# Attention as one stream of 128 heads, with operands laid out through DRAM and the projections in pieces between score tiles

**Trace summary.** How to read it: one execution, slowest core, us unless ns; L and a number is a source line. 1 busy time by engine, 2 the same in 40 slices (tenths; PEclk the granted TensorE clock), 3 DMA queues, 4 the chain that set the end, 5 groups by cost and what they waited for, 6 DMA issues and landing times. The chain is left out here.

```text
span 3277.4 us, 40154 instructions
## 1 busy us (share of the span) xinstructions
PE 2490.3 (76%) x12861; PEld 1691.1 (52%) x12862; DVE 1658.2 (51%) x2484; ACT 1410.4 (43%) x1962; POOL 880.7 (27%) x607
## 2 busy tenths in 40 slices
PE   5677765747999737967967958954539999999996
PEld 2222221637999613323333323353338888888886
DVE  6999999334555446736737637644312222222221
ACT  5665652224555326827727728612312222222221
POOL 3888875100000110000000010007403333333332
PEclk7999988558999868988988988955559999999998
DMA  5022020496565320000000000047977676667534
GB/s 183 15 95 103 14 90 27 169 370 233 204 220 209 113 64 1 1 7 1 1 7 1 1 7 1 1 164 249 378 247 195 170 183 159 173 163 182 129 70 100
DMA packets 154673, 385.07 MB, mean 117 GB/s; under 512 B 19782, under 2 KB 32850, under 8 KB 148360
## 3 DMA queue, kind: packets, MB, share of 16 engines
q1 hardware_dynamic: 122696, 312.46, 27.3%
q0 software_dynamic: 31872, 71.26, 10.3%
HBM read 261.19 MB, written 126.83 MB: 118 GB/s over the span
## 5 line engine op out<-in xcount | busy, mean ns | idle before, releaser
L1815 PE MATMUL PS<-W,xh 128*128 x1792 | 391.8, 330 | 49.5 <-issue 29.4
L361 PE MATMUL PS<-hC,ident 128*128 128x512 f32 x512 | 274.8, 666 | 137.9 <-DVE hC L580 137.9
L1499 DVE TENSOR_REDUCE mx<-PS 128x1 f32<-128x512 f32 x512 | 328.4, 686 | 98.0 <-PE PS L1318 95.5
L1815 PEld LDWEIGHTS PS<-W,xh 128*128 128x128 f32 x1792 | 301.7, 189 | 75.4 <-issue 75.0
L1776 POOL DMA_INDIRECT Y<-ob,slots x112 | 177.8, 1588 | 525.4 <-ACT ob L1877 444.0
L254 POOL TENSOR_TENSOR dB<-Bt,du 128x1024 f32<-128x1024 f32 x128 | 300.4, 2361 | 68.1 <-DVE PS L573 66.3
L573 DVE TENSOR_TENSOR_SCAN PS<-PS,dB 128x1024 f32<-128x1024 f32 x128 | 293.8, 2296 | 27.6 <-ACT PS L486 13.2
L1417 ACT ACTIVATE PT<-PS 128x1024 f32<-128x1024 f32 x256 | 260.4, 1021 | 18.7 <-PE PS L1335 16.3
L361 PEld LDWEIGHTS PS<-hC,ident 128*128 128x128 f32 x512 | 95.9, 203 | 301.8 <-DVE hC L580 219.9
L1906 DVE TENSOR_TENSOR hf<-sg,PS 128x352 f32<-128x352 f32 x112 | 58.4, 522 | 381.3 <-ACT sg L1865 381.3
L486 ACT ACTIVATE PS<-dt,A 128x511 f32<-128x511 f32 x256 | 165.7, 683 | 187.0 <-DVE PS L573 186.9
(11 more groups left out here) (299 smaller groups left out, 5302.1 us busy)
## 6 DMA issues: line engine op xcount, KB each, us to landing
WX<-turnedt SPq DMA_DIRECT2D x16, 4352.0 KB, 15.2
W<-WX SPq DMA_DIRECT2D x272, 256.0 KB, 3.3
w<-in_L_ffn_w_dram SPq DMA_DIRECT2D x64, 1024.0 KB, 7.4
Bt<-BCD SPq DMA_DIRECT2D x16, 1024.0 KB, 6.6
Ct<-BCD SPq DMA_DIRECT2D x16, 1024.0 KB, 4.7
rawdt<-in_L_ffn_w_down_dram SPq DMA_DIRECT2D x16, 704.0 KB, 18.0
rawt<-in_L_ffn_w_gate_dram SPq DMA_DIRECT2D x16, 512.0 KB, 15.1
rawt<-in_L_ffn_w_up_dram SPq DMA_DIRECT2D x16, 512.0 KB, 16.0
```

What stands on the lines that cost most here:

```text
L361: last = pe.matmul(PS[:, YB, :], ident[:, :], hC[:, g % 2, j, :], start=False, stop=(r % CB == CB - 1 and j == NP2 - 1))
L1499: dve.tensor_reduce(a.mx[:, h % 2, t:t + 1], PS[:, 1 + u % 2, :], AX.X, ALU.max).then_inc(s.mx, 1)
L1815: last = pe.matmul(PS[:, 1 + 2 * (u % 2) + x, 0:F1], a[:, u % 2, c, :], weight(slot, at + (x * DC + c) * F1, F1), start=(c == 0 and n == 0 ...
```

**Timings so far.**

| | us |
|---|---|
| Time, median of 3 | 3286.91 (3279.62 to 3287.0) |
| Profiled execution, own time | 3279.06 |
| Its span | 3277.4 |
| PE busy | 2490.3 (76%) |
| DVE busy | 1658.2 (51%) |
| ACT busy | 1410.4 (43%) |
| POOL busy | 880.7 (27%) |

**Task.**

```python
# attention; x is (4, 512, 512), ctx (4, 512, 256), normalized x goes in
q = (x @ Wq).reshape(b, n, 32, 16)
k, v = jnp.split(ctx @ Wkv, 2, axis=-1)          # each to (b, 512, 32, 16)
q = apply_axial_rope(q, pos_map)                  # pairs (2i, 2i+1) turned by cos, sin
k = apply_axial_rope(k, ctx_pos_map)
logits = jnp.einsum('bqhd,bkhd->bhqk', q, k) * scale
w = jax.nn.softmax(logits, axis=-1)
attn = jnp.einsum('bhqk,bkhd->bqhd', w, v).reshape(b, n, 512)
x = x + tanh(g_xattn[1]) * (attn @ Wout + bout)
# last stage; h is the normalized x, 2048 rows, each in 6 of 16 experts
for e in range(16):
    out = jax.nn.silu(h @ w_gate[e].T) * (h @ w_up[e].T) @ w_down[e].T
    y = y + cw[:, e:e + 1] * out
```

**Patch.** The block per batch goes; one block holds a stream of steps, four to a head. Ahead of the stream the columns of Wq and Wk are reordered, so that the two halves of the rotated pairs lie on partitions 0 to 63 and 64 to 127, and cosines and sines are turned and stored in DRAM, one table a batch. q and k are projected with the features on the partitions, in eight chunks a batch, rotated (ScalarE writes the swapped halves, VectorE and GpSimd multiply, GpSimd adds), split into parts, stored to DRAM with six transfers a chunk, and loaded back per head as 96 rows: there is no transpose of a head. The first pass runs six heads ahead of the second; maxima are turned for four heads at once and moved into their rows by four small transfers. `attention_plan` names for every step which pieces of the next batch's projection or the last batch's output TensorE does after its score tiles; all of them share two PSUM banks, 6 and 7. The exponential takes one score tile instead of two. Steps -32 to 0 hold the projections of batch 0 alone. In the last stage the register loads of a block come before the turning of the hidden values, gate is finished before up begins, SiLU waits for gate alone, and `ob` has four slots instead of two. The core of the diff (removed lines of `attention_batch` are cut):

```diff
 PARTS = 6
 KROWS = PARTS * HD
-KS = 4
-PSLOT = 7
+KS = 10
+PSLOT = 6
 VW = 32
+LEAD = 6
+HEADS = B * NH
+NF = POSD * HALF
...
+        for b in range(B):
+            sp.wait_ge(s_tabE, 2 * (b + 1))
+            sp.dma_start(k.TAB[b], a.tab[:, :, :].rearrange("p x t -> p (x t)")).then_inc(s_tabS, 16)
...
+        for raw, W, n in ((rawq, a.Wq, DC), (rawk, a.Wk, KD)):
+            for c in range(n):
+                for w in range(2):
+                    pool.tensor_copy(W[:, c].rearrange("p (j w i) -> p j w i", w=2, i=P // 2)[:, :, w, :],
+                                     raw[:, c].rearrange("p (j i w) -> p j i w", w=2, i=P // 2)[:, :, :, w]).then_inc(s_perm, 1)
...
+def attention_plan():
+    plan = {}
+    def put(base, slot, quarter, *what):
+        plan.setdefault(4 * (base + slot) + quarter, []).append(what)
+    for b in range(-1, B + 1):
+        base = NH * b
+        if 0 <= b + 1 < B:
+            n = b + 1
+            for kd in range(KD):
+                put(base, kd, 1, "ctx", n, kd)
+            for t in range(TB):
+                put(base, 14 + t // 2, (0, 2, 2, 3)[t], "xn", n, t)
+                put(base, 24 + t, 2, "v", n, 0, t)
+                put(base, 28 + t, 2 * (t // 3), "v", n, 1, t)
+            for c, (x, j, at) in enumerate(((0, 0, ((2, 0), (3, 0))), (0, 1, ((3, 2), (4, 1))),
+                                            (1, 0, ((16, 0), (16, 2), (17, 0), (17, 2))), (1, 1, ((18, 0), (18, 2), (19, 0), (19, 2))),
+                                            (1, 2, ((20, 0), (20, 2), (21, 0), (21, 2))), (1, 3, ((22, 0), (22, 2), (23, 0), (23, 2))),
+                                            (0, 2, ((24, 0), (25, 0))), (0, 3, ((26, 0), (27, 0))))):
+                for i, (slot, quarter) in enumerate(at):
+                    put(base, slot, quarter, "y", NY * n + c, x, j, i, len(at))
+        if 0 <= b - 1 < B:
+            n = b - 1
+            for t in range(TB):
+                put(base, 4 + t // 2, 2 * (t % 2), "at", n, t)
+                for i in range(DC):
+                    put(base, 6 + 2 * t + i // 2, 2 * (i % 2), "out", n, t, i)
+    for g in range(HEADS // GH):
+        put(GH * g, -2, 1, "mt", g)
+        put(GH * g, 6, 3, "turn", g)
+    return plan
+NY = 8
+CHUNKS = ((0, 0), (0, 1), (1, 0), (1, 1), (1, 2), (1, 3), (0, 2), (0, 3))
+FIRST, LAST = -NH, HEADS + 15
...
+    OB, LB, MB = 5, 6, 7
...
+        def store_parts(c):
+            b, (x, j) = c // NY, CHUNKS[c % NY]
+            sp.wait_ge(s.pl, c + 1)
+            if c >= 1:
+                sp.wait_ge(s.st, 96 * c)
+            for r, part in enumerate((0, 0, 0, 1, 1, 2) if x else (0, 1, 2, 0, 1, 0)):
+                sp.dma_start(k.HK[b, j].rearrange("r h i t -> (r h i) t")[r * P:(r + 1) * P, x * S:(x + 1) * S], parts[:, c % 2, part, :]).then_inc(s.st, 16)
+        def load_head(n):
+            b, j = n // NH, n // 8 % 4
+            if n >= KS:
+                sp.wait_ge(s.S2, TB * (n - KS + 1))
+            sp.wait_ge(s.st, 96 * (NY * b + max(CHUNKS.index((0, j)), CHUNKS.index((1, j))) + 1))
+            sp.dma_start(a.kqT[0:KROWS, n % KS].rearrange("p x t -> p (x t)"), k.HK[b, j, :, n % 8]).then_inc(s.kq[n % KS], 16)
+        def move_max(g):
+            sp.wait_ge(s.mrE, g + 1)
+            for h in range(GH):
+                n = GH * g + h
+                sp.dma_start(a.kqT[KROWS:KROWS + 2, n % KS, 1, :], mrow[2 * h:2 * h + 2, g % 2, :]).then_inc(s.m[g % 2], 16)
...
+        for c in range(NY * B):
+            y, other = yt[:, c % 2, :], ysw[:, c % 2, :]
+            pool.wait_ge(s.sw, c + 1)
+            pool.wait_ge(s.tab, 16 * (c // NY + 1))
+            pool.tensor_tensor(other, other, a.tab[:, 1, :], ALU.mult).then_inc(s.ym, 1)
+            pool.wait_ge(s.ym, c + 1)
+            pool.wait_ge(s.t1, c + 1)
+            pool.tensor_tensor(y, y, other, ALU.add).then_inc(s.y, 1)
+            pool.wait_ge(s.ph, c + 1)
+            pool.tensor_tensor(y, y, parts[:, c % 2, 0, :], ALU.subtract).then_inc(s.r, 1)
+            pool.wait_ge(s.pm, c + 1)
+            if c >= 2:
+                pool.wait_ge(s.st, 96 * (c - 1))
+            pool.tensor_tensor(parts[:, c % 2, 2, :], y, parts[:, c % 2, 1, :], ALU.subtract).then_inc(s.pl, 1)
...
+        def first_pass(n, t):
+            if t == 0:
+                pe.wait_ge(s.kq[n % KS], 16 * (n // KS + 1))
+            u = TB * n + t
             if u >= 2:
...
+                pe.wait_ge(s.mx, u - 1)
+            pe.matmul(PS[:, u % 2, :], a.kqT[0:KROWS, n % KS, 1, t * P:(t + 1) * P], a.kqT[0:KROWS, n % KS, 0, :], start=True, stop=True).then_inc(s.S1, 1)
+        def second_pass(n, t):
+            if n % GH == 0 and t == 0:
+                g = n // GH
+                pe.wait_ge(s.m[g % 2], 64 * (g // 2 + 1))
+            u = TB * n + t
+            if u >= 3:
+                pe.wait_ge(s.P, u - 2)
+            pe.matmul(PS[:, 2 + u % 3, :], a.kqT[0:KROWS + 2, n % KS, 0, t * P:(t + 1) * P], a.kqT[0:KROWS + 2, n % KS, 1, :], start=True, stop=True).then_inc(s.S2, 1)
         def weighted(g, t):
             if t == 0:
...
+                pe.wait_ge(s.v, TB * (g // GH + 1))
                 if g >= 1:
...
+                    pe.wait_ge(s.OE, g)
+            pe.wait_ge(s.P, TB * (GH * g + GH - 1) + t + 1)
             for j in range(GH):
                 n = GH * g + j
...
+                last = pe.matmul(PS[j * VW:(j + 1) * VW, OB, :], a.V[:, g // GH % 3, t, n % (NH // 2), :], a.PT[:, n % PSLOT, t, :], start=(t == 0), stop=(t == TB - 1))
             if t == TB - 1:
                 last.then_inc(s.O, 1)
...
+        def project(c, x, j, i, n):
+            b = c // NY
+            if i == 0:
+                wide_bank((s.t1, c + 1))
+                if x:
+                    pe.wait_ge(s.xnE, TB * (b + 1))
+                else:
+                    pe.wait_ge(s.ctxE, KD * (b + 1))
+            W, rows = (a.Wq, rowsT) if x else (a.Wk, ctxT)
+            last = pe.matmul(PS[:, LB, :], W[:, i, j * P:(j + 1) * P], rows[:, i, :], start=(i == 0), stop=(i == n - 1))
+            if i == n - 1:
+                last.then_inc(s.Y, 1)
...
+        for n in range(FIRST, LAST):
+            for t in range(TB):
+                if 0 <= n + LEAD < HEADS:
+                    first_pass(n + LEAD, t)
...
+                    second_pass(n, t)
+                if n % GH < 2 and t % 2 == 1 and 0 <= n // GH - 1 < HEADS // GH:
+                    weighted(n // GH - 1, 2 * (n % GH) + t // 2)
+                for kind, *x in plan.get(TB * n + t, ()):
+                    if kind == "ctx":
+                        turn_ctx(*x)
+                    elif kind == "xn":
+                        turn_rows(*x)
+                    elif kind == "y":
+                        project(*x)
...
+        def probabilities(n, t):
+            u = TB * n + t
+            if t == 0 and n >= PSLOT:
+                act.wait_ge(s.O, (n - PSLOT) // GH + 1)
+            act.wait_ge(s.S2, u + 1)
+            act.activation(a.PT[:, n % PSLOT, t, :], PS[:, 2 + u % 3, :], ACT.Exp, scale=float(HD) ** -0.5).then_inc(s.P, 1)
...
+        def swapped(c):
+            act.wait_ge(s.Y, c + 1)
+            if c >= 2:
+                act.wait_ge(s.y, c - 1)
+            H = P // 2
+            act.activation(ysw[0:H, c % 2, :], PS[H:P, LB, :], ACT.Copy)
+            act.activation(ysw[H:P, c % 2, :], PS[0:H, LB, :], ACT.Copy).then_inc(s.sw, 1)
+        def high_part(c):
+            act.wait_ge(s.y, c + 1)
+            if c >= 2:
+                act.wait_ge(s.st, 96 * (c - 1))
+            act.activation(parts[:, c % 2, 0, :], yt[:, c % 2, :], ACT.Copy).then_inc(s.ph, 1)
+        def middle_part(c):
+            act.wait_ge(s.r, c + 1)
+            act.activation(parts[:, c % 2, 1, :], yt[:, c % 2, :], ACT.Copy).then_inc(s.pm, 1)
...
+            link(dve.reciprocal(den, sums[:, :, :, HD]))
+            dve.tensor_tensor(at[:, :, gg * GH * HD:(gg + 1) * GH * HD].rearrange("p t (h d) -> p t h d", h=GH), sums[:, :, :, 0:HD],
+                              den.unsqueeze(3).to_broadcast([P, TB, GH, HD]), ALU.mult).then_inc(s.OO, 1)
...
+        for n in range(FIRST, LAST):
+            b, slot = n // NH + 1, n % NH
+            for t in range(TB):
+                if 0 <= n + LEAD < HEADS:
+                    maxima(n + LEAD, t)
+                    if (n + LEAD) % GH == GH - 1 and t == TB - 1:
+                        max_parts((n + LEAD) // GH)
+                if n % GH == 2 and t == 0 and 0 <= n // GH - 1 < HEADS // GH:
+                    sums_out(n // GH - 1)
+                if n % GH == 3 and t == 1 and 0 <= n // GH - 1 < HEADS // GH:
+                    divided(n // GH - 1)
+                if b < B and (slot, t) in ((13, 0), (13, 2), (14, 2), (15, 0)):
+                    normal_rows(b, ((13, 0), (13, 2), (14, 2), (15, 0)).index((slot, t)))
+                for kind, *x in finished(TB * n + t - 1):
+                    if kind == "y":
+                        times_cos(x[0])
```

(155 more changed lines are left out.)

360 lines of the change are left out of this document (159 added, 201 removed).

**Outcome.** Change in run time: -6.4%.

The kernel after takes 3074.95 us (median of 4, 3070.62 to 3075.5) against 3286.95 us before: a ratio of 0.9357 (95% interval 0.9341 to 0.9373), 212 us less. The profiled execution has a span of 3073.5 us, 203.9 us under that of before, whose profiled execution was 8 us faster than its median.

A forecast was written before the change was run, and what follows sets the result against it. The prediction took TensorE to set the pace in the attention's heads. From 3287 us it took 255 for the attention (695 against 950) and 12 for the experts, giving 3020 us, range 2955 to 3100.

The forecast's parts named there:

- The stream of heads: Attention: 128 x 3.0 + 3 x 47 = 525 us of TensorE, taken as 575 for imperfect interleaving.
- TensorE sets the pace: Inside the heads: TensorE limits, VectorE and ScalarE follow; without transposes about 3.0 us of TensorE a head remain.
- The clock: Projections and output between score tiles: 66 us of TensorE at 0.77 shrink to about 47 at the full clock.
- The lead and the tail: Around the stream: first projections 60 us, ramp of six heads 15, last output 25, tables and weight permutation 20.
- The expert loop: Experts: TensorE waits 27.9 us for issue ahead of gate and up; earlier register loads take perhaps 12 of it.
- The way to the other side: Stream: inserted pieces stall first-pass banks, DRAM runs late, a head costs 7 us, ending about 3300; chance of slower 0.04.

**Why the prediction was right in its time and wrong in its terms.**

The kernel became 212 us faster, and the main cause is that the serial stretch between two batches of heads, in which TensorE was busy 66 of 116 us at a granted clock of 0.77, is now done between the score tiles. Before, 122, 121 and 120 us lay between the last second-pass tile of a batch and the first of the next. These gaps are gone, and from the first second-pass tile of the attention to the last it takes 673.5 us instead of 839.6; the lead and the end grew by 26 us, so the whole attention fell by 140 us, from 980.8 to 840.5. Of these 140 us the missing head transposes account for 31 if they weigh as they did when left out of the kernel before (3255.19 us); that the rest is the overlap is read from the two traces, and the overlap was not undone by itself. The second cause is 61 us from loading two registers of a block earlier in the expert loop, with the rotation of the loop that this needs, shown by that change alone in the kernel before, 3225.05 us against 3286.48.

- **The time.** 3020 us was forecast with a range of 2955 to 3100; 3074.95 us was measured. It lies in the range by luck, because two errors offset each other in part: the attention gave 140 us where 255 were expected, the expert loop 65 us where 12 were. With the 12 us expected of the loop the attention's 140 would have made 3135 us, outside the range.
- **The stream of heads, the step that failed.** The forecast took 3.0 us of TensorE's work a head, three times 47 us for the pieces, and 50 us for imperfect interleaving: 575 us. The stream took 674 us, 5.27 us a head. TensorE was busy 582 of them, where 525 were forecast, and idle 92. Eight heads without pieces take 29.3 us, 3.66 a head or 469 us for 128, where the work alone gave 384: this term was the most off. With the forecast's 141 us for the pieces that makes 610; the other 64 us are waits at shared banks and engines, the lower clock with them, and some 12 us by which the pieces took longer, 153 us from start to start without the idle time. The forecast's own figures say as much: 66 us of TensorE at a clock of 0.77 come to 51 us a batch at the full clock, and not to 47.
- **"TensorE sets the pace."** In the kernel before it did: amid the heads it was busy 98 of 100 us. The forecast then took 0.63 us a head off it for the head transposes. That is their busy time to the modelled end of each group, while the next matmul starts about 0.17 us before that end. With the head transposes and their copy left out of the kernel before, TensorE's busy time a head fell by 0.40 us, its idle time grew by 0.12, and the head became 0.28 us shorter (3.92 to 3.64), 31.3 us in all instead of 71. In the heads without pieces of the kernel after TensorE was busy 0.90 of the time, 3.3 us a head: so about 0.3 us of what was missing a head is work, and about 0.4 us is waiting, most of it listed as for VectorE's maxima. In each group of four heads two carry the product with V and take 4.0 and 3.9 us, and the others 3.6 and 3.1, with four reductions of 0.69 us each on VectorE. That VectorE limits those others is inferred from these lengths and waits; a product spread over the four heads was not tried.
- **The 64 us on top.** Of these, 46 are shown by reordering the same instructions, which left a stream of 628 us. Moving the turnings of the normalized rows away from the other users of bank 7, with the chunks behind them, gave 26 us: in the kernel after there are six uses of bank 7 in eight steps, TensorE idles about 1.3 us for the copy of the last one ahead of four of them, and the granted clock of that stretch is 0.63; with the turnings apart it was 0.88. Moving VectorE's product with the cosines two steps back in its order gave 27 us where the matmuls of a chunk are consecutive; both together gave 3024.55 us, 50 us under the kernel after. In between lies a theory that fell: giving bank 6 time between chunks, without touching VectorE's order, made the kernel 12 us slower (3087.18 us), since the wait moved to the maxima. The Trainium skill, "PSUM — Partial Sum Buffer", section "Engine vs sequencer instructions", says that the queues of ScalarE, VectorE and GpSimd are strictly first in, first out; the trace of that slower kernel agrees: a maximum whose scores were ready stood behind a product that waited 1.43 us.
- **The clock.** The forecast priced every piece at the full clock. The stream ran at 0.93 on average: in the stretch with a wait of about 1.3 us ahead of most pieces the rows show 0.63, and score tiles of 0.63 us instead of 0.38; behind it the granted clock is back at 1.00. The Trainium skill, "TensorE: Matmul & The Clock Gate", section "A second HAM failure mode: psum-queue depth-cycling", tells of short idles between groups of matmuls over cycling PSUM banks that make the clock go to and fro between its two levels; this stretch agrees with it.
- **The lead and the tail.** From the end of the stage before to the first second-pass tile it took 134 us. The 22 us that stood ahead of the attention's first batch already, 20 forecast for tables and weights, 60 for the first projections and 15 for the ramp of first passes made 117. The ramp is most of the difference: 26 us from the first first-pass tile (1263.9) to the first second-pass tile (1290.2). The last output took 33 us instead of 25. The operands' way through DRAM cost nothing that shows: in the stream TensorE's only listed wait for a transfer is 4.1 us, for the moved maxima.
- **The expert loop.** The forecast saw the right cost, TensorE waiting on issue ahead of gate and up, and read it from the wrong number: 27.9 us of idle TensorE, of which it took 12. The idle time counts from the modelled end of the transposes. Start to start, the gap between the turned rows and gate was about 0.7 to 0.8 us in three blocks of four and 1.3 to 1.4 us in the first block of each pass of the loop, and became 0.36 us in all: 58 us in sum, of the 61 that the earlier loading gave by itself. How much of it is the loads and how much the loop's jump, which moved with them, stays open. Finishing gate before up, and the four slots for the scaled rows, account for about 3 us at most.
- **The way to the other side**, 7 us a head, was far off: 5.27 were measured, although single heads took 9 to 10.9 us.

**What to carry to other kernels.**

When work of several engines is interleaved in fixed steps, compare the engines step by step and not by their sums, and ask of every inserted instruction what stands behind it in the same engine's order while it waits. Measure a gap from start to start, as an idle time behind a modelled end hides part of it; and price what is taken away from start to start too, as the busy times of short matmuls overlap. When a buffer's handover looks like the cause, reorder the instructions behind it before adding distance: distance alone moved the wait.

**What the runs showed of the hardware.**

Two register loads directly ahead of a group of matmuls went with a gap 0.3 to 0.4 us longer in three blocks of four, and about 1 us longer in the block behind the loop's jump; loaded ahead of the transposes, with the jump elsewhere, they cost nothing that shows. Eight transposes of 128 columns took 0.61 us to their modelled end, and the next matmul started 0.44 us after the first of them. ScalarE's copy of 64 x 512 elements takes 0.59 us and that of 128 x 512 takes 0.59 to 0.60 us, so two copies of half the partitions cost twice one. One exponential of 128 x 512 takes 0.596 us and one of 128 x 1024 takes 1.020 us.
